# An eight-batch decoder layer: a reordered attention stage, with its three normalisations on ScalarE

## The chip, the cores and the metric

The kernel runs on one NeuronCore of a Trainium2 chip. The metric is the device time of one execution in microseconds (us). Five engines work side by side and wait for each other through semaphores: TensorE (PE), VectorE (DVE), ScalarE (ACT), GpSimd (POOL) and SyncE (SP), the last of which only starts transfers.

## What is computed

One pre-norm decoder layer over x of 8 x 256 x 256, in float32: a retention block, a cross attention of 16 heads with rotary positions, and a mixture of 8 experts of which each token takes two. Cut to what matters:

```python
x = x + retention(layernorm(x))      # (Q K^T * decay) V, out transposed
x = x + xattn(layernorm(x), ctx)     # rope, causal softmax, 16 heads
x = x + experts(layernorm(x))        # top 2 of 8 by a gate

def layernorm(x, eps=1e-05):
    m, v = mean(x), var(x)           # over the last 256
    return (x - m) / sqrt(v + eps)
```

## The kernel before

**Two parts.** The first part does everything up to the gate for one batch of 256 tokens after the other; it writes x after both attentions to the output and scatters a record per token and expert choice (its normalised row, its number, its weight) into `xs`. The second part, the expert loop, goes through `xs` in 39 slots of 128 records, multiplies, and adds to the output by indirect transfers.

**The first part is a pipeline of three stages.** Each engine runs `body(s1, s2, s3)` once per round: s1 is the newest batch, s2 the one before it, s3 the one before that. s1 does the first layernorm (ln1), the retention, the second layernorm (ln2), and the q and k of the cross attention; s2 the scores, the softmax and the weighted values; s3 the output projection, the third layernorm (ln3), the gate, the ranking and the records. There are ten rounds; in the first and second and in the last two some stages are missing, and the six between are full (a loop of three turns with two rounds in each).

**The order is written out by hand**, once for each engine, as the list of steps in its `body`. An engine works its list strictly from the top; a step that waits holds up what stands behind it on that engine. A semaphore's name is the step that raises it: `xn`, `x1n` and `x2n` are the normalised tiles of ln1, ln2 and ln3.

**Steps on TensorE** (names as in the code): transposes `ctxT`, `xnT`, `x2nT`, `x1nT`; products `k`, `vc`, `qT`, `v`, `q`; `proj`, the output projection of s3; the scores s0 to s5 of s2 (`scores`), of which VectorE takes the maxima (`maximum`), `maxima_transposed` (mT), the scores again less their maxima, e0 to e5 (`shifted_scores`), which ScalarE exponentiates and GpSimd masks; `weighted_values` pv0 and pv1; `retention_scores` (aT) and `retention` (oT); `split_pairs` (kst, qst), transposes of the rotated k and q.

**Banks.** s0 to s5, mT, e0 to e5, pv0 and pv1 take turns in two places of PSUM, so s3 waits until the maximum of s1 is made, and the next round's s0 until `attention(0)` of this round has read pv0.

**A layernorm** runs over four engines: VectorE makes mean and variance (`statistics`, L1110 and L1116), GpSimd adds epsilon and takes the power -0.5 (`deviation`, L368 and L370), VectorE subtracts the mean and multiplies (`normalise`, L1124, two instructions of 128x256), TensorE transposes (L700), ScalarE copies out of PSUM (L481).

**The end of s3**: `ranking` on VectorE, `records` (L1191 to L1206), which ends with `dest_i`, the rows to scatter to; GpSimd then starts four indirect transfers, one by one (L414). On GpSimd, the next round's `deviation` of ln1 stands behind them. `attention(g)` (L1164, L1165) divides the weighted values on VectorE.

Of the kernel before, what the change touches and what calls it, by code (L numbers as in the profile page):

```python
# [17 lines left out]
P = 128  # L18
B, T, D = 8, 256, 256
TB = T // P  # L20
# [76 lines left out]
def build(nc, x, ctx, pos, w_q, w_k, w_v, wq, wk, wv, wo, wo_b, gate_w, w1, w3, w2, out):  # L97
# [3 lines left out]
    with ExitStack() as stack:  # L101
# [51 lines left out]
        ve, ve3, power = sb2("ve", [P, TB]), sb("ve3", [P, TB]), sb("power", [P, TB])  # L153
        xn, xnT = sb2("xn", [P, TB, D]), sb2("xnT", [P, KB, T])
# [71 lines left out]
        for n in ("ln1", "ln2", "ln3"):  # L226
            for part in ("st", "ag", "ve", "rs"):
                sem(f"{n}_{part}")
# [90 lines left out]
        def _(pool):  # L319
# [43 lines left out]
            def deviation(name, bt, mv, var, out_):  # L363
# [6 lines left out]
                nc.gpsimd.tensor_tensor(out_[:], var[:], power[:], ALU.pow).then_inc(S[name + "_rs"], 1)  # L370
# [12 lines left out]
            def body(s1, s2, s3):  # L383
                if s1:
                    deviation("ln1", s1, ag[s1.par], ve[s1.par], rs[s1.par])
                if s3:
                    deviation("ln3", s3, ag3, ve3, rs3)
# [6 lines left out]
                if s1:  # L394
                    deviation("ln2", s1, ag[s1.par], ve[s1.par], rs[s1.par])
# [72 lines left out]
        def _(act):  # L468
# [13 lines left out]

            def flat(t):
                return t.rearrange("p k t -> p (k t)")
# [37 lines left out]
            def body(s1, s2, s3):  # L522
                if s1:
                    copy_out("ctxT", s1, flat(ctxT[s1.par][:]), KB * T, "ctxT_sb")

# [17 lines left out]
                if s1:  # L543
                    round_turned(s1, "k")
                    copy_out("qT", s1, flat(qT[s1.par][:]), KB * T, "qT_sb")
                    copy_out("v", s1, flat(v[s1.par][:]), TB * D, "v_sb")
                if s2:
# [11 lines left out]
                if s2:  # L559
                    exp(s2, 0)  # L560
                    exp(s2, 1)
                    exp(s2, 2)
# [98 lines left out]
        def _(pe):  # L661
# [194 lines left out]
            def body(s1, s2, s3):  # L856
# [21 lines left out]
                if s2:  # L878
                    scores(s2, 3)
# [6 lines left out]
                if s2:  # L886
                    scores(s2, 4)
# [4 lines left out]
                if s2:  # L892
                    scores(s2, 5)
                if s1:
                    rows("v", s1, xnT[s1.par], wmat["WV"])
                if s2:
                    maxima_transposed(s2)
                if s1:
                    retention_scores(s1)
                    pe.wait_ge(S["k_lo"], s1.c)  # L900
                    split_pairs("kst0", s1)
                    split_pairs("kst1", s1)
                if s3:
# [5 lines left out]
                if s1:  # L909
                    retention(s1)  # L910
# [133 lines left out]
        def _(dve):  # L1044
# [74 lines left out]
            def normalise(name, bt, src, mv, r, dsts, done_name):  # L1119

                dve.wait_ge(S[name + "_rs"], bt.c)
                for dst in dsts:
                    for j in range(TB):
                        last = V.tensor_scalar(dst[:, j, 0:D], src[:, j, :], mv[:, j, 0:1], r[:, j:j + 1], ALU.subtract, ALU.mult)  # L1124
                last.then_inc(S[done_name], 1)

# [61 lines left out]
            def records(bt):  # L1188

                dve.wait_ge(S["ex"], bt.c)  # L1190
# [228 lines left out]
```

## Time and profile before

| | |
|---|---|
| median of 3 runs | 773.03 us (770.15 to 774.16) |
| the profiled execution | 777.55 us, its span 776.0 us |
| TensorE busy | 647.1 us, 83% of the span |
| VectorE busy | 442.3 us, 57% |
| ScalarE busy | 276.1 us, 36% |
| GpSimd busy | 213.2 us, 27% |

The span is the profiled stretch of one execution; the execution's own time is 1.55 us longer. Busy times count instructions at work, waits are not in them. The first part of the kernel takes about the first 400 us, the expert loop the rest.

### The profile page before, as it was taken

Reading aid. Unit: us, or ns where it says so; the run is one execution under the profiler, and the core shown is the slowest. Engines: PE = TensorE matmul, PEld = TensorE weight load, DVE = VectorE, ACT = ScalarE, POOL = GpSimd, SP = SyncE. Lnnn points to the kernel's source line nnn. Section 1 sums busy time; section 2 is a strip of 40 time slices with the busy share of each in tenths; the row PEclk is TensorE's granted clock in tenths of the full one; section 3 lists DMA queues with packets and bytes.
Section 4 is the critical chain, followed back from the end, with each engine's and each line's share of the span. In section 5 each row is a group of like instructions: output and inputs, shape, how many; then the busy total and the mean of one; then the engine's idle time right before and its main releaser. Section 6 shows DMA issues by size and latency. Waiting matters only on the chain.

```text
span 776.0 us, 20121 instructions
## 1 busy us (share of the span) xinstructions
PE 647.1 (83%) x7712; PEld 525.7 (68%) x7713; DVE 442.3 (57%) x817; ACT 276.1 (36%) x322; POOL 213.2 (27%) x267
## 2 busy tenths in 40 slices
PE   5678889788888889787518999999999899999994
PEld 4555656555565656554317898888888798889883
DVE  6254767677685867676755454544635455653331
ACT  2334343432524343463005352434325143432220
POOL 5102224141323424143331123132222313222222
PEclk9978989989898989987758999999999999999998
DMA  8200010000101000000443343341514225121110
GB/s 284 69 0 28 2 41 30 32 24 15 39 27 41 27 14 27 14 21 22 145 148 134 83 130 89 104 113 34 177 34 136 77 64 157 20 37 27 27 31 9
DMA packets 32196, 49.18 MB, mean 63 GB/s; under 512 B 4288, under 2 KB 25664, under 8 KB 32160
## 3 DMA queue, kind: packets, MB, share of 16 engines
q1 hardware_dynamic: 20192, 31.87, 12.0%
q0 software_dynamic: 9216, 14.19, 9.0%
q10 hardware_dynamic: 2752, 2.63, 1.0%
q8 instruction: 23, 0.38, 0.2%
q14 instruction: 13, 0.11, 0.0%
HBM read 36.93 MB, written 12.67 MB: 64 GB/s over the span
## 4 chain that ended last, share of the span: by engine, by line
PE 54%; DVE 22%; issue 9%; DMA 4%; POOL 4%; ACT 4%; DVEq 1%; ACTq 1%; POOLq 1%; SPq 0%
PE psum L970 19%; PE psum L981 12%; PE psum L709 7%; DMA out_dram<-x,meta 3%; DVE m L1157 3%; DVE wsplit L1213 3%; PE psum L799 2%; PE psum L700 2%; DVE xn L1124 2%; PE psum L718 2%; DVE st L1110 2%; DVE rden L1164 2%; ACT wsplit L519 2%; PE psum L817 1%; POOL rs L370 1%
## 5 line engine op out<-in xcount | busy, mean ns | idle before, releaser
L970 PE MATMUL psum<-v,wsplit 128*128 128x128 f16 x2496 | 145.1, 220 | 0.4 <-issue 0.3
L970 PEld LDWEIGHTS psum<-v,wsplit 128*128 128x128 f16 x2496 | 142.6, 98 | 1.8 <-issue 0.9
L1332 DVE TENSOR_TENSOR est<-psum,est 128x1024 f32<-128x1024 f32 x39 | 47.7, 1223 | 116.0 <-PE psum L970 115.9
L439 POOL DMA_INDIRECT out_dram<-x,meta x39 | 65.9, 1689 | 126.1 <-DVE x L1373 117.4
L981 PE MATMUL psum<-wsplit,KS 128*128 128x256 f16 x624 | 72.5, 273 | 12.5 <-issue 8.2
L593 ACT ACTIVATE est<-psum 128x1024 f32<-128x1024 f32 x39 | 39.9, 1024 | 109.9 <-PE psum L970 109.9
L981 PEld LDWEIGHTS psum<-wsplit,KS 128*128 128x128 f16 x624 | 58.9, 98 | 24.9 <-issue 18.4
L970 PE MATMUL psum<-xn,wsplit 128*128 128x128 f16 x1248 | 73.5, 221 | 2.4 <-DVE est L1332 1.2
L970 PEld LDWEIGHTS psum<-xn,wsplit 128*128 128x128 f16 x1248 | 71.7, 99 | 4.7 <-issue 4.5
L1213 DVE SCALAR_TENSOR_TENSOR wsplit<-raw_w,wsplit 128x2048 f32 (+1 forms) x24 | 54.2, 2288 | 21.9 <-ACT wsplit L519 14.9
L433 POOL DMA_DIRECT2D xrec<-xs x41 | 23.7, 579 | 149.7 <-issue 146.1
L495 ACT ACTIVATE wsplit<-psum 128x1024 f32<-128x1024 f32 x48 | 48.9, 1023 | 39.0 <-PE psum L782 38.9
L1157 DVE TENSOR_REDUCE m<-psum 128x4 bf16<-128x1024 f32 (+1 forms) x48 | 57.0, 1214 | 6.0 <-PE psum L765 5.8
L329 POOL TENSOR_SCALAR_AFFINE_SELECT wsplit<-wsplit 128x512 f32<-128x512 f32 (+1 forms) x48 | 38.8, 821 | 59.7 <-ACT wsplit L495 59.7
L519 ACT ACTIVATE wsplit<-raw_w 128x2048 f32 (+1 forms) x24 | 44.8, 1905 | 11.9 <-PE psum L981 9.1
L368 POOL TENSOR_SCALAR ve<-ag 128x2 f32<-128x2 f32 x24 | 5.3, 223 | 159.1 <-DVE ag L1116 159.0
L600 ACT ACTIVATE KS<-est 128x1024 f16<-128x1024 f32 x26 | 27.4, 1053 | 59.7 <-DVE est L1332 59.7
L1336 DVE TENSOR_TENSOR KS<-est,KS 128x1024 f16<-128x1024 f32 x26 | 31.8, 1224 | 22.5 <-ACT KS L600 22.5
L981 PE MATMUL psum<-wsplit,QS 128*128 128x256 f16 x312 | 37.8, 280 | 6.4 <-issue 4.1
L414 POOL DMA_INDIRECT xs<-rec_,dest_i x32 | 33.6, 1050 | 30.9 <-DVE dest_i L1206 23.6
L981 PEld LDWEIGHTS psum<-wsplit,QS 128*128 128x128 f16 x312 | 30.3, 100 | 13.4 <-issue 9.4
L799 PE MATMUL psum<-wsplit,vpad 128*32 128x128 f32 (+1 forms) x512 | 35.7, 347 | 3.3 <-ACT wsplit L495 3.1
(211 smaller groups left out, 1027.0 us busy)
## 6 DMA issues: line engine op xcount, KB each, us to landing
raw_w<-in_L_ffn_w_dram SPq DMA_DIRECT2D x24, 1024.0 KB, 5.4
xrec<-xs POOLq DMA_DIRECT2D x42, 130.0 KB, 2.4
cin<-in_ctx_dram SPq DMA_DIRECT2D x8, 256.0 KB, 2.8
xin<-in_x_dram SPq DMA_DIRECT2D x8, 256.0 KB, 3.0
out_dram<-x ACTq DMA_DIRECT2D x8, 256.0 KB, 2.3
out_dram<-x,meta POOLq DMA_INDIRECT x39, 3.8
xs<-padrec ACTq DMA_DIRECT2D x4, 130.0 KB, 2.7
xs<-padrec SPq DMA_DIRECT2D x4, 130.0 KB, 2.9
```

The costliest lines, as they stand in the source:

```text
L329: return nc.gpsimd.affine_select(out=t, in_=t, pattern=pattern, compare_op=op, fill=fill, base=base_, channel_multiplier=cm)
L439: pool.indirect_dma_start(out=out_rows, out_offset=bass.IndirectOffsetOnAxis(ap=meta[k % UNROLL][:, 0:1].bitcast(U32), axis=0), in_=yw[k % ...
L495: nc.scalar.activation(dst, src, ACT.Exp, scale=SCALE).then_inc(exp_ready[u], 1)
L519: nc.scalar.activation(dst, raw_w[:, at], ACT.Copy, scale=WSCALE).then_inc(S["up_hi" if part < UP_PARTS else "down_hi"], 1)
L593: nc.scalar.activation(su[:], ring[2 * k % TURNS][:, :], ACT.Silu, scale=1.0 / WSCALE).then_inc(S["su"], 1)
L709: last = nc.tensor.matmul(r[:, j * D:(j + 1) * D], lhs[:, k, j * P:(j + 1) * P], w[:, k, :], start=(k == 0), stop=(k == KB - 1))
L799: last = nc.tensor.matmul(r[o:o + QUAD, at + kb * P:at + T], value, exps[:, e0:e0 + T - kb * P], start=(i == 0 and kb == 0 and at == 0), s ...
L970: last = nc.tensor.matmul(r[:, f * P:(f + 1) * P], w, rows_[:, kb, :], start=(kb == 0 and n == 0), stop=(kb == KB - 1 and n == 2))
L981: last = nc.tensor.matmul(ring[3][:, BANK:BANK + D], rows_[:, f, :], w, start=(f == 0 and n == 0), stop=(f == FB - 1 and n == 2))
L1157: V.tensor_reduce(dst, place(f"s{u}", bt.par).rearrange("p (o i k) -> p o i k", o=2, k=nk), AX.X, ALU.max).then_inc(S["m"], 1)
L1213: V.scalar_tensor_tensor(lo, raw_w[:, at], WSCALE, hi, ALU.mult, ALU.subtract).then_inc(S["up_split" if part < UP_PARTS else "down_split"], 1)
L1332: V.tensor_tensor(h[:], ring[(2 * k + 1) % TURNS][:, :], su[:], ALU.mult).then_inc(S["h"], 1)
```

## The change

Three things change in the first part; the expert loop is as before.
- `normalise` goes from VectorE to ScalarE: `activation(Identity)` with a scale and a bias for each row, out = r * x + shift. GpSimd's `deviation` makes the shift, -mean * r, with two more instructions behind the power; `_rs` is raised by the second of them. On ScalarE ln1 stands behind the copy of `ctxT`, ln3 behind the copy of `v`, and ln2 between the second and the third exponential.
- TensorE's order: s3 goes behind `qT`, s4 behind `proj`, s5 behind `v`, the transposed maxima behind the retention scores, and the retention product ahead of the transposes of x2n and of e0.
- VectorE's order: the k remainder goes ahead of the fourth maximum, the fifth maximum behind the statistics of ln3, and `attention(0)` ahead of `records`. `records` waits for the earlier scatters by itself now.

```diff
@@ build: new tiles and semaphores
+        shift, shift3 = sb2("shift", [P, TB]), sb("shift3", [P, TB])
-            for part in ("st", "ag", "ve", "rs"):
+            for part in ("st", "ag", "ve", "pow", "rs"):
@@ gpsimd
-            def deviation(name, bt, mv, var, out_):
+            def deviation(name, bt, mv, var, out_, bias_):
...
-                nc.gpsimd.tensor_tensor(out_[:], var[:], power[:], ALU.pow).then_inc(S[name + "_rs"], 1)
+                nc.gpsimd.tensor_tensor(out_[:], var[:], power[:], ALU.pow).then_inc(S[name + "_pow"], 1)
+                nc.gpsimd.tensor_scalar(bias_[:], mv[:, :, 0], -1.0, None, ALU.mult).then_inc(S[name + "_pow"], 1)
+                pool.wait_ge(S[name + "_pow"], 2 * bt.c)
+                nc.gpsimd.tensor_tensor(bias_[:], bias_[:], out_[:], ALU.mult).then_inc(S[name + "_rs"], 1)
@@ scalar
+            def normalise(name, bt, src, r, bias_, dst, done_name):
+                act.wait_ge(S[name + "_rs"], bt.c)
+                for j in range(TB):
+                    last = nc.scalar.activation(dst[:, j, :], src[:, j, :], ACT.Identity, bias=bias_[:, j:j + 1], scale=r[:, j:j + 1])
+                last.then_inc(S[done_name], 1)
...
                     copy_out("ctxT", s1, flat(ctxT[s1.par][:]), KB * T, "ctxT_sb")
+                    normalise("ln1", s1, xin[s1.par], rs[s1.par], shift[s1.par], xn[s1.par], "xn")
...
                     copy_out("v", s1, flat(v[s1.par][:]), TB * D, "v_sb")
+                if s3:
+                    act.wait_ge(S["scattered"], 16 * TOPK * TB * s3.b + 16)
+                    normalise("ln3", s3, x2, rs3, shift3, x2n, "x2n")
...
                     exp(s2, 1)
+                if s1:
+                    normalise("ln2", s1, x1[s1.par], rs[s1.par], shift[s1.par], xn[s1.par], "x1n")
+                if s2:
                     exp(s2, 2)
@@ tensor (the same steps, moved)
                     scores(s2, 2)
-                if s2:
-                    scores(s2, 3)
...
                     columns("qT", s1, wmat["WQ"], xnT[s1.par])
                 if s2:
-                    scores(s2, 4)
+                    scores(s2, 3)
...
                     rows("proj", s3, atT, wmat["woT"])
                 if s2:
+                    scores(s2, 4)
+                if s1:
+                    rows("v", s1, xnT[s1.par], wmat["WV"])
+                if s2:
                     scores(s2, 5)
                 if s1:
-                    rows("v", s1, xnT[s1.par], wmat["WV"])
+                    retention_scores(s1)
                 if s2:
                     maxima_transposed(s2)
                 if s1:
-                    retention_scores(s1)
...
                     split_pairs("kst1", s1)
+                    retention(s1)
...
                     shifted_scores(s2, 0)
-                if s1:
-                    retention(s1)
@@ vector (normalise and its three calls go; the wait of ln3 goes to ScalarE and into records)
-                    normalise("ln1", s1, xin[p1], ag[p1], rs[p1], [xn[p1]], "xn")
                     rotate(s1, "k")
...
                     maximum(s2, 2)
+                if s1:
+                    remainder(s1, "k")
+                if s2:
                     maximum(s2, 3)
-                if s1:
-                    remainder(s1, "k")
-                if s2:
-                    maximum(s2, 4)
...
                     statistics("ln3", s3, x2, st3, ag3)
                 if s2:
+                    maximum(s2, 4)
                     maximum(s2, 5)
...
-                    dve.wait_ge(S["scattered"], 16 * TOPK * TB * s3.b + 16)
-                    normalise("ln3", s3, x2, ag3, rs3, [x2n], "x2n")
...
-                    normalise("ln2", s1, x1[p1], ag[p1], rs[p1], [xn[p1]], "x1n")
...
                     remainder(s1, "q")
+                if s2:
+                    attention(s2, 0)
                 if s3:
                     records(s3)
                 if s2:
-                    attention(s2, 0)
                     attention(s2, 1)
```

On TensorE, in a full round, behind the v product: L808 is the transposed maxima, L817 the retention scores, L746 the split transposes of k, L700 the transposes of x2n, L777 and L782 the step e0, and L828 to L831 the retention product. Before:

```order
L808 MATMUL psum<-ident_b,m 128x128 x2
L817 MATMUL psum<-qT,xnT 128x256 x2
L817 MATMUL psum<-qT,xnT 128x128 x2
L746 MATMUL psum<-ident_h,split 128x128 x16
L700 MATMUL psum<-ident,x2n 128x128 x4
L777 MATMUL psum<-QS,KS 128x256 x4
L782 MATMUL psum<-mT,minus 128x256 x4
L828 MATMUL psum<-a,v 128x128
L829 MATMUL psum<-a,v 128x128
L831 MATMUL psum<-a,v 128x128
L828 MATMUL psum<-a,v 128x128
L829 MATMUL psum<-a,v 128x128
```

After, L837 being the retention scores, L828 the maxima, L766 the split transposes, L848 to L851 the retention product, L720 the transposes of x2n and L797 the begin of e0:

```order
L837 MATMUL psum<-qT,xnT 128x256 x2
L837 MATMUL psum<-qT,xnT 128x128 x2
L828 MATMUL psum<-ident_b,m 128x128 x2
L766 MATMUL psum<-ident_h,split 128x128 x16
L848 MATMUL psum<-a,v 128x128
L849 MATMUL psum<-a,v 128x128
L851 MATMUL psum<-a,v 128x128
L848 MATMUL psum<-a,v 128x128
L849 MATMUL psum<-a,v 128x128
L851 MATMUL psum<-a,v 128x128
L720 MATMUL psum<-ident,x2n 128x128 x4
L797 MATMUL psum<-QS,KS 128x256 x4
```

The maxima come behind the retention scores, and the transposes of x2n and e0, which stood ahead of the retention product, now stand behind it.

On VectorE, at the end of a full round, behind the q remainder: records, and the first of the two attentions (L1164, L1165), with the semaphores that each row waits for. Before:

```order
L1191 TENSOR_SCALAR wf<-ex 128x2 [waits ex]
L1192 RECIPROCAL wf<-wf 128x2 [waits ex1]
L1193 COPY rec_<-wf 128x2 [waits w_first]
L1194 TENSOR_TENSOR rec_<-wf,ex 128x2
L1197 COPY rec_<-tok 128x2 x2
L1201 TENSOR_TENSOR posn<-psum,base 128x16 [waits pre_ps]
L1203 TENSOR_TENSOR base<-base,psum 128x8 [waits posn]
L1204 TENSOR_TENSOR sp<-selc,posn 128x32
L1205 TENSOR_REDUCE dest<-sp 128x4 [waits sp]
L1206 CAST dest_i<-dest 128x4 [waits dest]
L1164 RECIPROCAL rden<-psum 128x256 [waits pv0_ps,base]
L1165 TENSOR_TENSOR atT<-psum,rden 128x256 [waits rden0]
```

After, with L1176 and L1177 for the attention:

```order
L1176 RECIPROCAL rden<-psum 128x256 [waits pv0_ps]
L1177 TENSOR_TENSOR atT<-psum,rden 128x256 [waits rden0]
L1205 TENSOR_SCALAR wf<-ex 128x2 [waits scattered]
L1206 RECIPROCAL wf<-wf 128x2 [waits ex1]
L1207 COPY rec_<-wf 128x2 [waits w_first]
L1208 TENSOR_TENSOR rec_<-wf,ex 128x2
L1211 COPY rec_<-tok 128x2 x2
L1215 TENSOR_TENSOR posn<-psum,base 128x16 [waits pre_ps]
L1217 TENSOR_TENSOR base<-base,psum 128x8 [waits posn]
L1218 TENSOR_TENSOR sp<-selc,posn 128x32
L1219 TENSOR_REDUCE dest<-sp 128x4 [waits sp]
L1220 CAST dest_i<-dest 128x4 [waits dest]
```

The first attention, which waits for pv0, stands ahead of the records, and with it of dest_i, for which GpSimd's scatters wait.

## Rows read from the trace of the kernel before

**Rows 1.** Windows: stretch, length, busy us (instructions) by engine, PE clock, DMA share.
```profile
89.00:348.00 259.00, 219.19 (x2183) 150.34 (x2181) 186.10 (x385) 102.69 (x128) 82.93 (x113) 0.90 0.08 26
402.00:776.00 374.00, 334.61 (x4760) 310.26 (x4760) 175.78 (x233) 131.96 (x140) 90.44 (x82) 0.97 0.30 79
```

**Rows 2.** Chain that ended last, by time: start us, us, engine and line.
```profile
89.06 0.77 DVE st L1110 x2
...
347.99 3.50 DVE m L1157 x3
```

**Rows 3.** Timeline from a projection on: start us, us, instruction, idle before and releaser.
```profile
229.30 1.89 PE L709 MATMUL psum<-woT,atT 128*128 128x256 f32 x8
...
234.36 0.28 PE L808 MATMUL psum<-ident_b,m 128*128 128x128 bf16 x2 [0.80 <-DVE m L1157]
...
237.40 0.66 PE L700 MATMUL psum<-ident,x2n 128*128 128x128 f32 x4 [0.47 <-DVE x2n L1124]
...
238.63 0.49 PE L828 MATMUL psum<-a,v 128*128 128x128 f32 x2
...
240.28 0.69 DVE L1260 TENSOR_TENSOR x<-psum,xin 128x512 f32<-128x512 f32 x1 [2.93 <-PE psum L831]
...
244.73 0.66 PE L700 MATMUL psum<-ident,xn 128*128 128x128 f32 x4 [2.20 <-DVE xn L1124]
...
245.43 0.60 ACT L481 ACTIVATE xnT<-psum 128x512 f32<-128x512 f32 x1 [1.83 <-PE psum L700]
...
246.40 3.78 PE L709 MATMUL psum<-wqT,xnT 128*128 128x256 f32 x8
```

**Rows 4.** Timeline, the same round's end and the next projection.
```profile
253.42 1.23 DVE L1144 TENSOR_TENSOR split<-turned,split 128x1024 f16<-128x1024 f32 x1 [1.12 <-ACT split L506]
...
255.57 1.27 POOL L403 TENSOR_TENSOR x<-x,bias 128x512 f32<-128x512 f32 x1
...
255.85 1.02 DVE L1193 COPY rec_<-wf 128x2 f32<-128x2 f32 x1
...
257.71 0.17 DVE L1206 CAST dest_i<-dest 128x4 uint32<-128x4 f32 x1
...
257.75 0.64 PE L799 MATMUL psum<-wsplit,vpad 128*32 128x256 f32 x8
...
259.58 0.42 DVE L1165 TENSOR_TENSOR atT<-psum,rden 128x256 f32<-128x256 f32 x1
...
260.49 0.66 PE L700 MATMUL psum<-ident,cin 128*128 128x128 f32 x4
...
262.62 0.96 POOL L414 DMA_INDIRECT xs<-rec_,dest_i  x1 [0.30 <-issue]
...
266.55 0.66 PE L700 MATMUL psum<-ident,xn 128*128 128x128 f32 x4
...
269.67 0.39 PE L760 MATMUL psum<-KS,QS 64*128 64x256 f16 x4 [1.82 <-DVE m L1157]
...
272.60 1.89 PE L709 MATMUL psum<-woT,atT 128*128 128x256 f32 x8
```

**Rows 5.** Windows within that round, columns as in rows 1.
```profile
229.00:242.00 13.00, 11.73 (x102) 8.96 (x98) 6.81 (x15) 5.79 (x8) 2.09 (x4) 1.00 0.06 20
246.00:255.00 9.00, 8.87 (x68) 5.23 (x68) 5.24 (x15) 4.24 (x6) 1.87 (x3) 0.50 0.00 0
```

**Rows 6.** By line: ns min/median/max and first, last start; or busy, mean ns.
```profile
L1124 DVE TENSOR_SCALAR xn<-x,ag,rs x16: 407/712/715, 36.9 to 329.6; 128x256 f32<-128x256 f32 x16
...
L1191 DVE TENSOR_SCALAR wf<-ex x8: 169/1056/1057, 123.7 to 394.8; 128x2 f32<-128x2 f32 x8
...
L370 POOL TENSOR_TENSOR rs<-ve,power 128x2 f32<-128x2 f32 x24 | 17.2, 717 | 2.0
...
L585 ACT ACTIVATE v<-psum 128x256 f16<-128x256 f32 x27 | 9.9, 366 | 14.6 <-PE psum L952 14.6
...
L368 POOL TENSOR_SCALAR ve<-ag 128x2 f32<-128x2 f32 x24 | 5.3, 223 | 159.1 <-DVE ag L1116 159.0
```

More of the change, by code:

```diff
@@ L384, in body @@
                 if s1:
-                    deviation("ln1", s1, ag[s1.par], ve[s1.par], rs[s1.par])
+                    deviation("ln1", s1, ag[s1.par], ve[s1.par], rs[s1.par], shift[s1.par])
                 if s3:
-                    deviation("ln3", s3, ag3, ve3, rs3)
+                    deviation("ln3", s3, ag3, ve3, rs3, shift3)
                     pool.wait_ge(S["consts"], 1)
@@ L394, in body @@
                 if s1:
-                    deviation("ln2", s1, ag[s1.par], ve[s1.par], rs[s1.par])
+                    deviation("ln2", s1, ag[s1.par], ve[s1.par], rs[s1.par], shift[s1.par])
                 if s2:
@@ L892, in body @@
                 if s2:
-                    scores(s2, 5)
+                    scores(s2, 4)
                 if s1:
@@ L896, in body @@
                 if s2:
+                    scores(s2, 5)
+                if s1:
+                    retention_scores(s1)
+                if s2:
                     maxima_transposed(s2)
                 if s1:
-                    retention_scores(s1)
                     pe.wait_ge(S["k_lo"], s1.c)
@@ L1117, in statistics @@
                 last.then_inc(S[name + "_ag"], 1)
[L1119 to L1125, printed above, removed]
             def rotate(bt, name):
@@ L1190, in records @@
                 dve.wait_ge(S["ex"], bt.c)
+                dve.wait_ge(S["scattered"], 16 * TOPK * TB * bt.b + 16)
                 then(V.tensor_scalar(w_first[:], ex[:], 1.0, None, ALU.add), "ex1", bt.c)
@@ L1235, in body @@
                     maximum(s2, 2)
-                    maximum(s2, 3)
                 if s1:
@@ L1239, in body @@
                 if s2:
-                    maximum(s2, 4)
+                    maximum(s2, 3)
                 if s3:
@@ L1253, in body @@
                     V.tensor_tensor(a[p1][:], place("aT", p1)[:, 0:T + P], decay[:], ALU.mult).then_inc(S["a_sb"], 1)
-                if s3:
-                    dve.wait_ge(S["scattered"], 16 * TOPK * TB * s3.b + 16)
-                    normalise("ln3", s3, x2, ag3, rs3, [x2n], "x2n")
                 if s1:
```

## The prediction

> **What bounds the kernel now.** I read busy time and clock by stretch first. The second half, from 402 us to the end, is the expert loop: TensorE is busy for 334.61 of 374 us at a granted clock of 0.97, and the change touches nothing there [rows 1]. The change acts in the attention stage, and nearly all of it in the six full rounds from 89 to 348 us, where TensorE is busy for 219.19 of 259 us at a clock of 0.90 [rows 1]. The chain of waits names the start of the third round, 89.06 us, and of the ninth, 347.99 us [rows 2], so a full round takes 258.93 / 6 = 43.2 us. No engine fills it. The round is a loop of waits, so what I price is that loop.
>
> I take one round apart, from one projection to the next, and cut it at the starts of four TensorE steps.
> - Leg A, from the end of the projection (229.30 + 1.89 = 231.19) to the transposes of the second normalised tile (244.73): 13.54 us [rows 3]. TensorE waits in it 0.80 us for the last maximum, 0.47 us for x2n and 2.20 us for xn [rows 3].
> - Leg B, from there to the end of the q product (246.40 + 3.78 = 250.18): 5.45 us [rows 3].
> - Leg C, from there to the transposes of the next batch's first normalised tile (266.55): 16.37 us [rows 4].
> - Leg D, from there to the end of the next projection (272.60 + 1.89 = 274.49): 7.94 us, with 1.82 us of waiting for a maximum [rows 4].
>
> Together 43.3 us, an ordinary round.
>
> The clock is the second thing to see. At 229 to 242 us it is granted in full (2.4 GHz); after the idle 2.20 us it is half (1.2 GHz) for 246 to 255 us, while TensorE is busy all the time [rows 5]. The q product takes 3.78 us then; the projection, with the same eight matmuls, takes 1.89 us at full clock [rows 3]. A wait of 2 us thus costs about as much again behind it. The waits of 0.80 and 0.47 us brought no fall [rows 3, 5].
>
> **What the change does, leg by leg.**
>
> Leg A. TensorE now runs s4 behind the projection (about 0.6 us more in this leg), and s5 and the retention scores ahead of the transposed maxima, so that the last maximum is made during the retention scores: two maxima, of 1.17 us each (three take 3.50) [rows 2], start 1.9 us behind the projection (0.7 us for x2 and 1.2 for its statistics) and end near 4.4 us, when the retention scores end too; I leave 0.1 of the 0.80 us. The retention product moves ahead of the x2n transposes and e0, which together take 238.63 - 237.40 = 1.23 us, and of the 0.47 us of waiting before them [rows 3]. Before, the residual add started at 240.28 us, 9.09 us behind the projection's end [rows 3]. Now: 9.09 + 0.6 - 0.70 - 1.23 - 0.47 = 7.3 us.
>
> From that add to the transposes takes 4.45 us now (240.28 to 244.73) [rows 3]. VectorE's two normalising instructions, 0.712 us each [rows 6], leave it: 1.35 us for the pair, overlapped. What comes in has three parts. GpSimd makes a negated mean, like its other tensor_scalar at 0.223 us, a hand-over of about 0.08, and a product of 2 columns, which no row shows: at least the 0.223 us of a tensor_scalar and at most the 0.717 us of the power with the same shapes [rows 6]. I take 0.25, as nothing but the power itself explains why that one is long. Then ScalarE makes two instructions of 128x256: at least 0.366 us each, as its plain copy of that size [rows 6], and at most 0.6, as its copy of 512 columns [rows 3]; I take 0.8 us for the pair. Sum: 4.45 - 1.35 + 0.55 + 0.8 = 4.45 us. So the move to ScalarE is paid for by what it saves, and the transposes start at 7.3 + 4.45 = 11.75 us.
>
> What changes is what TensorE has to do in those 4.45 us: e1, the gate and e2, 2.4 us before (4.45 + 0.1 less 2.2), and now x2n's transposes and e0 as well, 3.6 us. The wait falls from 2.20 to about 0.85 us, close to the waits that brought no fall. x2n no longer matters: ScalarE has it about 4.5 us behind the projection, and it is wanted at 7.3. The third exponential, which now queues behind the normalisation, delays the copy of the transposes by about 0.25 us.
>
> Leg B. Transposes 0.66, hand-overs and the 0.6 us copy with that 0.25: 1.6 us; then the q product at full clock, 1.89. That makes 3.5 us, against 5.4 if the clock falls again.
>
> Leg C. VectorE ends the q remainder 4.47 us after the q product (253.42 + 1.23 - 250.18) [rows 4]. Then attention(0), now first: from dest_i at 257.88 to 259.58 + 0.42 it is 2.1 us here [rows 4], say 2.2; pv0 is done by then at full clock. Records follow. They take 257.88 - 254.65 = 3.2 us now [rows 4], of which two tiny instructions take 1.06 (the median) and 1.02 us [rows 4, 6]. The first takes 0.169 us at its shortest [rows 6]; the second ran beside GpSimd's bias add, which began at 255.57 us [rows 4]. Behind attention(0) that add is nearly over, so I take off 0.89 and, for the second, 0.85, and leave 0.1 for what remains of it: 1.6 us, and dest_i lands at 8.3 us, against 7.7 before (257.88). From dest_i to the end of the four scatters is 5.7 us (263.58) [rows 4], since they are issued by GpSimd one by one, and the next batch's deviation is queued behind them there: about 1.05 us for its two instructions (0.223 and 0.717 with a hand-over) [rows 6], 0.55 for the two new ones, 0.85 on ScalarE, 0.05. That is 8.2, so the transposes start at 16.5 us; I take 16.6. Before: 16.37. TensorE finishes the work ahead of them at about 14.3 us: pv1 follows the remainder by some 1.1 us of split transposes and takes 2.7 (257.75 to 260.49), so it ends near 8.3, and from ctxT to these transposes lie 6.06 us here (260.49 to 266.55), nearly all work [rows 4]. So this wait grows to about 2.2 us, the size that brought the half clock in leg A.
>
> The Trainium skill, "SBUF — State Buffer", section on the shared port pair, says that VectorE and GpSimd take that pair in turn, each for a whole instruction, and that ScalarE has ports of its own. The 0.712 us median against 0.407 us at the shortest of the same VectorE instruction [rows 6] agrees; by that rule nothing of GpSimd holds the normalisations on ScalarE.
>
> Leg D. VectorE no longer normalises ahead of the k rotation, so the maximum that TensorE waited 1.82 us for is ready early, and only two score steps' worth of work changes places. What is left: transposes and their copy 1.5 us, the qT product 1.8, s3 0.6, the projection 1.89: 5.75 us at full clock. After a wait of 2.2 us I expect a fall here; at half clock about 5.4 us of that work is TensorE's own, and with half clock over half of its full length it takes 2.7 us more: 8.4 us.
>
> Sum per round: 11.75 + 3.5 + 16.6 + 8.4 = 40.2 us, against 43.3: 3.1 us, six times, 18.5 us. Outside the six rounds I count +0.6 for the first round's longer chain, -0.9 for the second's earlier retention product, +0.8 for the records behind attention(0) in the last but one and +0.7 for the last round's chain, +1.2 us together. Net -17.3 us. The profiled execution took 777.55 us, so 760.2; the median of the runs shown is 773.03, 4.5 lower, and on that scale 755.7, say **756 us**.
>
> The Trainium skill, "ScalarE: Activation LUTs", section on what a table load costs, adds about 93 ns for each per-row operand of an activation, and its rules for authors tell to leave adds and multiplies to VectorE. No row here has such an activation. By its figures the pair would take about 1.0 us and not 0.8, an estimate, and the sum some 2.5 us less gain.
>
> **The rivals.**
> - *No fall at all.* The clock stays whole in leg D too: 37.6 us a round, 5.7 x 6 = 34 us off, 740 us. For it: behind its 1.82 us wait the projection of this round took 1.89 us, full speed, 3 us later [rows 4]. Against it: the longer wait.
> - *Both falls.* The wait of 0.85 us in leg A turns out longer (a dear ScalarE pair, the product at 0.72) and the clock falls there as it does now: leg B 5.4, pv0 later and leg C 17.2: 42.8 us, 0.5 x 6 less 1.2 us, 771 us: no change.
> - *Slower: the scatters.* attention(0) waits for pv0 on VectorE, and records, the scatters and the next deviation are queued behind it. With a half clock in leg B pv0 ends as late as it does here, 6.5 us after the q product, attention(0) at 8.7, and if records keep their 3.2 us, dest_i comes at 11.9 and the transposes at 20.1. The round is 11.75 + 5.4 + 20.1 + 8.4 = 45.7 us, 2.4 x 6 + 1.2 us more, and the time 789. It decides from the point where dest_i lands later than about 11.4 us after the q product (8.3 and the 3.1 us of gain).
> - *It does nothing:* the loop is held by something that I do not see, such as a bank read late; 773 us. The buffers and their order are as before, which speaks against.
>
> **How the numbers follow.** My forecast, one fall in leg D: 0.48, range 750 to 766. No fall: 0.20. Both falls: 0.16. Scatters: 0.12. Nothing: 0.04. Two in ten left out gives 739 to 775. Below 0.5% (4 us) this kernel's measurement can tell nothing from no change. Faster takes the first two and a part of the third: 0.73; same 0.14; slower 0.13.
>
> **What would show it.** In the profile after: a residual add about 7.3 us behind the projection's end; a wait of under 1.2 us before the second transposes and a q product of 1.9 us; records of about 1.6 us; a first-normalisation wait of about 2 us and a half clock behind it; no wait for a maximum at s3. The prediction is wrong if the q product still takes 3.8 us, if ScalarE's pair takes over 1.2 us, or if dest_i lands past 11.4 us.

## The result, and the profile after

The changed kernel takes 767.24 us (763.04 to 772.12, 20 runs) against 771.19 us (767.09 to 775.21, 20 runs): ratio 0.9952, 95% interval 0.9929 to 0.9974. That is 4 us where 17 were forecast: the interval lies below 1, but by the prediction's own bound of 0.5% it counts as no change. The ratios here and below leave out executions over 1.5% above the fastest of their kernel, which is one in all, of the ninth experiment, still in the median given there. The profiled execution took 764.07 us, its span 762.5.

I cut each of the five rounds between the first six projections of the loop as the prediction cut one of them, the fourth. Means over the five, us:

| | A | B | C | D | round |
|---|---|---|---|---|---|
| before | 13.55 | 5.62 | 15.63 | 8.55 | 43.35 |
| forecast | 11.75 | 3.5 | 16.6 | 8.4 | 40.2 |
| after | 11.90 | 5.34 | 17.42 | 7.41 | 42.08 |

Leg A came as forecast. Leg B missed by 1.84 us and C by 0.8; D gave 1.0 back. The first part ends with the first transposes of the expert loop, at 407.35 us before and 398.90 after: 8.45 us less in the two profiled executions. The expert loop, which is the same code, took 368.6 and 363.6 us in them, so 5 of the 13.5 us between the two profiles are not the change's.

The windows answer to [rows 1] and [rows 5]: the five rounds, the expert loop, leg A of the fourth round, the stretch behind it, and leg D.

```profile
96.65:307.07 210.42, 184.34 (x1828) 128.15 (x1829) 134.08 (x290) 96.58 (x135) 78.83 (x125) 0.89 0.09 29
393.00:762.50 369.50, 332.73 (x4760) 309.37 (x4760) 176.26 (x234) 132.03 (x140) 87.25 (x82) 0.98 0.30 80
224.00:236.00 12.00, 10.39 (x103) 7.91 (x104) 8.43 (x24) 8.22 (x12) 5.21 (x12) 1.00 0.22 66
236.00:246.00 10.00, 9.36 (x124) 6.38 (x123) 4.33 (x8) 5.05 (x8) 3.83 (x5) 0.83 0.00 0
256.00:262.00 6.00, 4.41 (x20) 2.97 (x22) 3.36 (x4) 3.11 (x5) 0.33 (x2) 0.72 0.00 0
```

Before, TensorE fell to half clock once in a round, behind the second transposes, and in two of the five again in leg D (9.35 and 9.58 us there, 7.94 in the others). After, it falls twice in every round: behind the second transposes (0.83 over 236 to 246 us) and behind the next batch's first ones (0.72 over 256 to 262).

Legs A and B of the fourth round in the timeline, answering to [rows 3]:

```profile
221.56 1.89 PE L729 MATMUL psum<-woT,atT 128*128 128x256 f32 x8
...
227.26 1.09 ACT L492 ACTIVATE x2n<-x,shift,rs 128x256 f32<-128x256 f32 x2 [0.79 <-POOL shift L375]
...
227.87 0.28 PE L828 MATMUL psum<-ident_b,m 128*128 128x128 bf16 x2
...
230.28 0.60 PE L720 MATMUL psum<-ident,x2n 128*128 128x128 f32 x4
...
230.48 0.69 DVE L1269 TENSOR_TENSOR x<-psum,xin 128x512 f32<-128x512 f32 x1 [2.03 <-PE psum L851]
...
232.78 0.72 POOL L372 TENSOR_TENSOR rs<-ve,power 128x2 f32<-128x2 f32 x1
...
233.59 0.23 POOL L373 TENSOR_SCALAR shift<-ag 128x2 f32<-128x2 f32 x1
...
233.90 0.27 POOL L375 TENSOR_TENSOR shift<-shift,rs 128x2 f32<-128x2 f32 x1
...
234.21 1.09 ACT L492 ACTIVATE xn<-x,shift,rs 128x256 f32<-128x256 f32 x2 [0.70 <-POOL shift L375]
...
235.35 0.66 PE L720 MATMUL psum<-ident,xn 128*128 128x128 f32 x4 [1.53 <-ACT xn L492]
...
236.74 3.68 PE L729 MATMUL psum<-wqT,xnT 128*128 128x256 f32 x8
```

The maxima and x2n are waited for no more, and the residual add starts 7.03 us behind the projection's end (223.45), not 9.09. But from the add to the second transposes it takes 4.87 us instead of 4.45, TensorE stands idle 1.53 us of it, and the q product still takes 3.68.

Legs C and D, answering to [rows 4]:

```profile
245.15 1.76 DVE L1176 RECIPROCAL rden<-psum 128x256 f32<-128x256 f32 x1 [0.26 <-PE psum L819]
...
246.94 0.42 DVE L1177 TENSOR_TENSOR atT<-psum,rden 128x256 f32<-128x256 f32 x1
...
247.28 0.16 DVE L1205 TENSOR_SCALAR wf<-ex 128x2 f32<-128x2 f32 x1
...
247.67 0.17 DVE L1207 COPY rec_<-wf 128x2 f32<-128x2 f32 x1
...
248.68 0.17 DVE L1220 CAST dest_i<-dest 128x4 uint32<-128x4 f32 x1
...
253.60 0.96 POOL L419 DMA_INDIRECT xs<-rec_,dest_i  x1 [0.30 <-issue]
...
254.63 0.23 POOL L370 TENSOR_SCALAR ve<-ag 128x2 f32<-128x2 f32 x1
...
254.94 0.72 POOL L372 TENSOR_TENSOR rs<-ve,power 128x2 f32<-128x2 f32 x1
...
255.75 0.39 POOL L373 TENSOR_SCALAR shift<-ag 128x2 f32<-128x2 f32 x1
...
256.22 0.20 POOL L375 TENSOR_TENSOR shift<-shift,rs 128x2 f32<-128x2 f32 x1
256.45 1.09 ACT L492 ACTIVATE xn<-xin,shift,rs 128x256 f32<-128x256 f32 x2 [5.93 <-POOL shift L375]
...
257.59 1.11 PE L720 MATMUL psum<-ident,xn 128*128 128x128 f32 x4 [2.43 <-ACT xn L492]
...
261.97 0.39 PE L780 MATMUL psum<-KS,QS 64*128 64x256 f16 x4
...
262.52 1.89 PE L729 MATMUL psum<-woT,atT 128*128 128x256 f32 x8
```

dest_i lands at 248.85, 8.43 us behind the end of the q product (240.42). The deviation starts without a wait right behind the last scatter: the scatters set leg C, through GpSimd. s3 (L780 at 261.97) waits for no maximum.

The new instructions, and the first one of the records, by line (ns min/median/max; first and last start), answering to [rows 6]:

```profile
L492 ACT ACTIVATE xn<-x,shift,rs x16: 583/593/601, 34.7 to 318.3; 128x256 f32<-128x256 f32 x16
...
L1205 DVE TENSOR_SCALAR wf<-ex x8: 157/157/169, 121.1 to 386.3; 128x2 f32<-128x2 f32 x8
```

### The profile page after: what moved, and what is told of

It reads as the page before. It is cut to its first block, busy times and chain, and to the rows that moved or that the text cites. A ratio compares the mean times of both kernels' runs of the same rounds, so it can differ in the third digit from the quotient of the medians.

```text
span 762.5 us, 20189 instructions
## 1 busy us (share of the span) xinstructions
PE 642.0 (84%) x7712; PEld 523.5 (69%) x7713; DVE 412.0 (54%) x769; ACT 299.4 (39%) x370; POOL 224.3 (29%) x315
## 4 chain that ended last, share of the span: by engine, by line
PE 66%; DVE 11%; issue 7%; ACT 6%; POOL 6%; DMA 2%; ACTq 1%; DVEq 1%; POOLq 0%
PE psum L990 24%; PE psum L1001 14%; PE psum L729 8%; PE psum L819 5%; PE psum L738 3%; POOL xs L419 2%; DVE wsplit L1227 2%; PE psum L720 2%; DVE rden L1176 2%; ACT xn L492 2%; PE psum L766 2%; POOL rs L372 2%; PE psum L785 1%; PE psum L780 1%; DVE st L1130 1%
## 5 line engine op out<-in xcount | busy, mean ns | idle before, releaser
L444 POOL DMA_INDIRECT out_dram<-x,meta x39 | 62.1, 1593 | 130.4 <-DVE x L1381 122.3
L419 POOL DMA_INDIRECT xs<-rec_,dest_i x32 | 36.1, 1128 | 38.8 <-DVE dest_i L1220 31.4
L720 PE MATMUL psum<-ident,xn 128*128 128x128 f32 x64 | 15.0, 378 | 30.6 <-ACT xn L492 30.6
```

The lines of the kernel that those rows point to most:

```text
L419: pool.indirect_dma_start(out=xs, out_offset=bass.IndirectOffsetOnAxis(ap=dest_i[:, col:col + 1], axis=0), in_=rec[c][:, j, :], in_offset= ...
L444: pool.indirect_dma_start(out=out_rows, out_offset=bass.IndirectOffsetOnAxis(ap=meta[k % UNROLL][:, 0:1].bitcast(U32), axis=0), in_=yw[k % ...
```

## The experiments

Two theories stood after the result. One: the change lost its gain to half clocks, since a shorter wait still brings one in leg B and the longer wait of leg C a second one. The other: the gain went into longer work, above all ScalarE's normalisation. Legs are means of the five rounds of each profiled execution; the clock is that granted over the same five rounds; 772.5 to 773.0 us was the kernel before beside all timed runs from the first to the tenth. Line numbers are those of each kernel.

| | A | B | C | D | round | clock | us |
|---|---|---|---|---|---|---|---|
| before | 13.55 | 5.62 | 15.63 | 8.55 | 43.35 | 0.90 | 771.2 |
| after | 11.90 | 5.34 | 17.42 | 7.41 | 42.08 | 0.89 | 767.2 |
| 1 order alone | 11.73 | 5.72 | 16.95 | 6.62 | 41.02 | 0.88 | 763.0 |
| 2 ScalarE alone | 13.41 | 5.79 | 16.61 | 6.12 | 41.93 | 0.90 | 769.5 |
| 3 after, records first | 11.90 | 5.72 | 16.52 | 5.71 | 39.86 | 0.91 | 752.9 |
| 4 after, both waits overfilled | 13.35 | 3.28 | 19.53 | 5.66 | 41.82 | 0.99 | 773.0 |
| 5 as 3, one wait filled | 12.11 | 3.46 | 16.45 | 5.71 | 37.73 | 0.99 | 741.1 |
| 6 after, both waits filled | 12.05 | 3.48 | 17.38 | 5.71 | 38.61 | 0.99 | 753.2 |
| 7 after, scatter wait on GpSimd | 11.91 | 5.33 | 17.42 | 7.39 | 42.04 | 0.89 | 765.5 |
| 8 as 1, records first | 11.89 | 5.13 | 15.61 | 5.72 | 38.34 | 0.93 | 742.5 |
| 9 as 8, one wait filled | 12.18 | 4.04 | 15.53 | 5.71 | 37.46 | 0.96 | 734.9 |
| 10 before, one wait filled | 13.54 | 3.33 | 15.47 | 9.46 | 41.81 | 0.96 | 759.1 |

**1. The order alone**: the changed kernel with the normalisations back on VectorE, where they stood.

```diff
-                    normalise("ln1", s1, xin[s1.par], rs[s1.par], shift[s1.par], xn[s1.par], "xn")
+                    normalise_v("ln1", s1, xin[p1], ag[p1], rs[p1], [xn[p1]], "xn")
...
```

> The new orders of TensorE and VectorE, with the three normalisations still made by VectorE (behind the first maximum, behind the decayed scores, behind the statistics of ln2) and GpSimd's two extra instructions gone. Theory 1 (the order brings the gain; ScalarE's pair of 1.14 us and GpSimd's 0.67 us lengthen the two chains and give a part of it back): the wait chain from the residual add to the second transposes falls from 4.90 to 4.5 us, leg C from 17.4 to about 16.4, and the time is 3 to 9 us below the changed kernel's 767, 758 to 764 us. Theory 3 (the move to ScalarE brings the gain, by emptying VectorE ahead of the maxima): at least 771 us, since the k rotation again waits behind the first normalisation.

Measured: 762.99 us, ratio 0.9836 (0.9782 to 0.9891). The order gives leg A its 1.8 us without ScalarE. Leg C grows by 1.3 us in the mean, but not evenly. In three rounds it is 16.2 to 16.4 us, 0.8 above four of the five rounds before (15.3 to 15.6), as `dest_i` lands 8.6 us behind the end of the q product and not 7.7. In the other two it is 18.0 us: TensorE is at half clock from 272.9 to 283.0 us in one of them, pv0 is read 6.6 us behind the q product (277.71) and `dest_i` lands 10.3 behind it.

```profile
284.34 1.76 DVE L1173 RECIPROCAL rden<-psum 128x256 f32<-128x256 f32 x1 [2.16 <-PE psum L808]
...
287.88 0.17 DVE L1217 CAST dest_i<-dest 128x4 uint32<-128x4 f32 x1
```

That is the chain of the prediction's third rival, the scatters, in two rounds of five. Of the 1.8 us by which the changed kernel's leg C grew, the order makes about 0.8.

**2. ScalarE alone**: the changed kernel with TensorE's and VectorE's order of before, `normalise` on ScalarE.

```diff
                 if s3:
                     records(s3)
                 if s2:
+                    attention(s2, 0)
                     attention(s2, 1)
...
```

> The old orders of TensorE and VectorE, with the three normalisations on ScalarE. Theory 1: the chain to the second transposes grows from 4.49 to 4.9 us, leg C by about 0.9, and only the wait for the maximum ahead of s3 (1.82 us in leg D) goes: 43.1 us a round against 43.35, the time of the kernel before within 3 us, 768 to 774 us. Theory 3: at most 767 us.

Measured: 769.49 us, ratio 0.9958 (0.9928 to 0.9988). Leg C is 1.0 us longer than before, with the order of before: that much the pair on ScalarE and its shift cost there. Leg D is 2.4 us shorter: the wait of 1.82 us for the maximum ahead of s3 is gone, since no normalisation stands ahead of it on VectorE, and no half clock falls there in any of the five rounds.

**3. Records first**: of the changed kernel only one step is put back.

```diff
-                if s2:
-                    attention(s2, 0)
                 if s3:
                     records(s3)
                 if s2:
+                    attention(s2, 0)
                     attention(s2, 1)
```

> The changed kernel with records ahead of attention(0) again. Theory 1 (leg C is the way from dest_i through four scatters and GpSimd's deviation): dest_i comes 0.7 us earlier, the first transposes too, in each of six rounds, and the last scatters earlier as well: 4 to 6 us less than the changed kernel, about 762 us. Rival (the early attention is what helps, as it frees the bank of s0): the waits ahead of s0 and s1 come back, and the time is 2 to 4 us above the changed kernel's, 770 us.

Measured: 752.91 us, ratio 0.9731 (0.9691 to 0.9771): 14 us from one moved step, where 4 to 6 were expected. Leg C loses only 0.9 us a round; 1.7 are leg D's, where the clock stays whole, which I had not counted on. TensorE's wait ahead of the first transposes, 2.4 to 3.4 us in the changed kernel, is 0.4 to 1.5 us here. A part of it lies some 7 us earlier, ahead of s0, which waits 0.5 to 0.9 us for `attention(0)` in four of the rounds: the wait that the rival named came back, but the time fell. Leg B keeps its fall. Both pairs of transposes in one round, what follows them, and s0 between:

```profile
228.27 1.11 PE L720 MATMUL psum<-ident,xn 128*128 128x128 f32 x4 [1.53 <-ACT xn L492]
...
230.39 3.50 PE L729 MATMUL psum<-wqT,xnT 128*128 128x256 f32 x8
...
243.77 0.40 PE L780 MATMUL psum<-KS,QS 64*128 64x128 f16 x8 [0.81 <-DVE atT L1177]
...
250.44 0.66 PE L720 MATMUL psum<-ident,xn 128*128 128x128 f32 x4 [1.41 <-ACT xn L492]
...
254.26 1.89 PE L729 MATMUL psum<-woT,atT 128*128 128x256 f32 x8
```

A wait of 1.53 us has half clock behind it and one of 1.41 us has none.

**4. Both waits overfilled**: dummy products on TensorE ahead of both transposes, 12 ahead of the first and 6 ahead of the second.

```diff
+                    if s2:
+                        r = unit("x1nT", s1)
+                        for n in range(6):
+                            nc.tensor.matmul(r[:, 0:T], wmat["WV"][:, 0, 0:P], wmat["WV"][:, 0, :], start=True, stop=True)
                     pe.wait_ge(S["x1n"], s1.c)
                     transposes("x1nT", s1, xn[s1.par])
```

> The changed kernel with matmuls of no use in TensorE's two waits: 12 of 128x256 float32 ahead of the first transposes, 6 ahead of the second, written to the bank that the transposes overwrite. Theory 1 (both waits drop the clock to half, and the q and qT products pay for it): the q product takes 1.89 and not 3.7 us, leg B falls from 5.3 to 3.5, leg D from 7.4 to about 5.8, some 3.4 us in each of six rounds: 747 to 752 us. Rival (the rounds are bound by the chain over VectorE, GpSimd and ScalarE, and a slow product is hidden in it): no change, 765 to 769 us.

Measured: 772.97 us, ratio 0.9998 (0.9969 to 1.0028). The filling outlasted the waits, and legs A and C grew by 1.4 and 2.1 us. But the clock is granted at 0.99, B falls to 3.28 and D to 5.66: the half clocks come from these two waits. The filling had to be cut.

**5. Records first, and the one wait left filled**, with three dummy products.

```diff
+                        for n in range(3):
```

> The third run's kernel (records ahead of attention(0)) with three dummy products of 128x256 in float32 on TensorE ahead of the second transposes, in place of the idle 1.53 us there; each takes about 0.46 us by the run with both fillings. Nothing is computed with them. Theory 1 (the half clock behind that wait is what leg B lost): leg A stays at 11.9 us, B falls from 5.7 to 3.3, C stays at 16.5, D at 5.7, 37.4 us a round against 39.9; time about 738 us. Rival (the filling only shifts the loss: the q product at full speed is waited for elsewhere, or the next wait drops the clock in its stead): B 3.3 but C longer by the same 2 us, as leg C is set by pv0, ranking or the scatters; time 750 to 754 us.

Measured: 741.1 us, ratio 0.9584 (0.9548 to 0.962). B 3.46 and C unchanged, against the rival. The filling, the transposes without a wait, and the q product at full speed:

```profile
223.44 1.56 PE L941 MATMUL psum<-WV 128*128 128x256 f32 x6
225.03 0.66 PE L720 MATMUL psum<-ident,xn 128*128 128x128 f32 x4
...
226.42 1.99 PE L729 MATMUL psum<-wqT,xnT 128*128 128x256 f32 x8
```

**6. The changed kernel, both waits filled, not outlasted**: three and six dummy products.

> The changed kernel with half the filling of the fourth run: three dummy products ahead of the second transposes (1.4 us for the wait of 1.53) and six ahead of the next batch's first ones (2.75 us for a wait of up to 3.4). Theory 1 (both half clocks follow from these two waits, and the fourth run lost its gain only because its filling outlasted the waits): leg A 11.9, B 3.3, C 17.4, D 5.7, 38.3 us a round against 42.1, time about 746 us. Rival (a filled TensorE gives nothing back, since the loop is set by VectorE and GpSimd): the round stays within 1 us of 42, time 762 to 772 us.

Measured: 753.19 us, ratio 0.9734 (0.9695 to 0.9773). The round is 38.61 us where 38.3 were expected; the profiled expert loop was a long one, 373.2 us, and the time lies 7 us above the expectation. So the half clocks alone cost the changed kernel 14 us. Leg C stays at 17.4 us: its length is the work's, not the clock's.

**7. The wait for the scatters on GpSimd** in place of ScalarE.

```diff
+                    pool.wait_ge(S["scattered"], 16 * TOPK * TB * s3.b + 16)
+                    nc.gpsimd.tensor_tensor(spare[:], power[:], power[:], ALU.mult)
...
-                    act.wait_ge(S["scattered"], 16 * TOPK * TB * s3.b + 16)
                     normalise("ln3", s3, x2, rs3, shift3, x2n, "x2n")
```

> The changed kernel with the wait for the earlier scatters moved from ScalarE (ahead of the third normalisation, with v's and q's copies behind it) to GpSimd, behind the deviation, where a product of 128x2 into a tile of its own carries it. Theory 1 (the wait ends late in the last round alone, by about 2 us): the third normalisation of the last round starts 2 us sooner behind its shift, the six full rounds stay at 42.1 us, time about 2 us less, 765 us, hard to tell from no change. Rival (ScalarE is held by the scatters in the full rounds too, and this is what makes the second transposes late): leg A falls below 11.5 us and the time by over 4 us.

Measured: 765.51 us, ratio 0.9905 (0.987 to 0.9939), 1.7 us below the changed kernel's median; the intervals overlap. The rounds are unchanged. What moved is the last batch's x2n, here in the changed kernel and then in this one:

```profile
376.41 0.20 POOL L375 TENSOR_TENSOR shift<-shift,rs 128x2 f32<-128x2 f32 x1
378.58 0.60 ACT L492 ACTIVATE x2n<-x,shift,rs 128x256 f32<-128x256 f32 x1 [22.45 <-DMA xs<-rec_,dest_i]
```

```profile
375.74 0.19 POOL L376 TENSOR_TENSOR shift<-shift,rs 128x2 f32<-128x2 f32 x1
375.97 0.60 ACT L494 ACTIVATE x2n<-x,shift,rs 128x256 f32<-128x256 f32 x1 [20.26 <-POOL shift L376]
```

From the shift's end, x2n starts 1.97 us later in the changed kernel and 0.04 us later here. It is a loss of the last round alone.

**8. The order with records first, VectorE's normalisations**: the first experiment with the edit of the third.

> The order without ScalarE's normalisations (they stay on VectorE) and with records ahead of attention(0), so that beside the third run it tells what the move to ScalarE is worth once records come first. Theory 1 (ScalarE's pair with its shift costs 0.4 us in leg A and 0.9 in leg C, and frees VectorE's maxima ahead of s3 and s4, which matter only when TensorE does not wait anyway): A 11.5 to 11.7, B 5.7, C 15.9, D 5.9 to 6.5, 39.0 to 39.8 us a round, time 747 to 753 us, level with the third run or better. Rival (the move to ScalarE is what carries the third run's gain, as it ends the wait for a maximum at s3): D 7.5 or more, 40.8 us or more a round, time 759 us or more.

Measured: 742.49 us, ratio 0.9604 (0.9562 to 0.9646), 10 us below the third experiment. The rival falls: D is 5.72 without ScalarE. Leg A is level (TensorE's part 0.4 us longer, the chain 0.4 shorter), C 0.9 us shorter, and B 0.6, as the half clock lasts a shorter time in three of the rounds. One round in the timeline, from the second transposes to the next batch's first ones:

```profile
224.07 0.67 PE L709 MATMUL psum<-ident,xn 128*128 128x128 f32 x4 [1.12 <-DVE xn L1133]
...
225.75 3.78 PE L718 MATMUL psum<-wqT,xnT 128*128 128x256 f32 x8
...
243.95 0.23 POOL L370 TENSOR_SCALAR ve<-ag 128x2 f32<-128x2 f32 x1 [1.01 <-DVE ag L1125]
...
244.26 0.72 POOL L372 TENSOR_TENSOR rs<-ve,power 128x2 f32<-128x2 f32 x1
...
245.81 0.66 PE L709 MATMUL psum<-ident,xn 128*128 128x128 f32 x4
```

From the power's end (244.98) to the transposes it is 0.83 us here; in the third experiment it is 1.78 (248.66 to 250.44), and that is the 0.9 of leg C. In this round the deviation waits 1.01 us for VectorE's statistics. In three of the five it starts right behind the last scatter, as in the changed kernel, but 0.7 to 0.9 us sooner behind the q product. And a wait of 1.12 us is still followed by half clock.

**9. The fastest version**: the eighth with two dummy products ahead of the second transposes.

> The eighth run's kernel (the order, normalisations on VectorE, records ahead of attention(0)) with two dummy products of 128x256 in float32 on TensorE, 0.92 us, in the idle 1.12 us ahead of the second transposes. Theory 1: that wait is the last one with a half clock behind it, B falls from 5.1 to 3.4 us, A 11.9, C 15.5, D 5.7, 36.5 us a round against 38.3, time about 731 us, 10 us below the filled version with ScalarE's normalisations (741.1). Rival (with the pair on VectorE leg C is bound by VectorE behind the q product, so the two microseconds come back as a wait there): C 17 us, time 740 to 743 us.

Measured: 734.88 us, ratio 0.9486 (0.944 to 0.9532). C stays, so the rival falls. In three of the five rounds the clock still dropped, in two of them over the filling itself, which then lasted longer than the wait:

```profile
220.66 2.08 PE L930 MATMUL psum<-WV 128*128 128x256 f32 x4
222.53 1.06 PE L709 MATMUL psum<-ident,xn 128*128 128x128 f32 x4
...
224.38 1.99 PE L718 MATMUL psum<-wqT,xnT 128*128 128x256 f32 x8
```

Hence a round of 37.46 us where 36.5 were expected.

**10. The kernel before, its wait filled**: four dummy products, nothing else changed.

> The kernel before with four dummy products of 128x256 in float32 on TensorE, 1.85 us, in the idle 2.20 us ahead of the second transposes, and nothing else changed. Theory 1 (that wait's half clock costs leg B alone about 2 us in each round, before as after): A 13.55, B 5.6 to 3.4, C 15.6, D 7.5 to 8.5, 40.0 to 41.1 us a round against 43.3, time 753 to 760 us: more than the whole change gave. Rival (the half clock of before is hidden, since the loop is held by ranking, the scatters and VectorE, so that C grows by what B loses): time 769 to 773 us.

Measured: 759.09 us, ratio 0.9822 (0.9784 to 0.9859), so the filling alone gives 14 us, more than the whole change. B falls to 3.33; D grows to 9.46, where a half clock now falls in four of the five rounds behind the waits for maxima. The rival falls.

**11 and 12. The changed kernel again, unaltered, with a profile**, since its executions lie at about 765 and about 770 us.

> The changed kernel again, unaltered, for a second profile: its executions lie at about 765 us (mean granted clock 0.919) and about 770 us (0.905), and the profiled one was of the first kind. Theory 1 (the waits ahead of the two transposes are of a length at which the clock falls in some rounds and not in others, and the executions of about 770 us have more such rounds): where this execution is one of 770 us, the first expert transposes come about 5 us later than 398.9 us, with longer legs B or D in some rounds, and the expert loop takes 364 us as before. Rival (the 5 us are the expert loop's own): first expert transposes at 399 us, expert loop 368 to 370 us.

> The same once more, since one execution may fall on either of the two kinds. Theory 1: as said of the run before it, a longer first part goes with a lower mean clock. Rival: the first part stays at 399 us in both, and the expert loop varies.

Measured: 772.04 and 764.39 us. The second repeats the first profile (first expert transposes 399.29 us, rounds 42.09). In the first they come at 405.32 us, 6.4 later, the expert loop takes 365.1 us, and legs B and D are 5.79 and 7.72: the longer time lies in the first part, against the rival. The five rounds by windows:

```profile
98.71:313.27 214.56, 188.75 (x1827) 130.19 (x1829) 134.08 (x290) 96.89 (x135) 78.61 (x125) 0.86 0.09 29
```

The clock is 0.86 there against 0.89. The same waits, to 0.1 us, bring more or less half clock from one execution to the next. So the profiled execution of the result is one of the better ones, that of the kernel before (777.55 us) lies above all its 20 timed runs, and the medians' difference is smaller than that of the profiles.

## Why the prediction was wrong, step by step

- **Leg A, TensorE's order**: held. Residual add 7.0 us behind the projection (7.3 forecast), x2n ready 4.9 us behind it (4.5), no wait left for the maxima.
- **Leg A, the price of the normalisation**: mis-sized. The pair takes 1.09 us and a hand-over of 0.05 (0.8 forecast); from the power's end to the shift's it is 0.67 (0.55). The chain is 4.87 us instead of 4.45, and TensorE has 3.34 us of work in it instead of 3.6.
- **Leg B, the step that failed**: "The wait falls from 2.20 to about 0.85 us, close to the waits that brought no fall." It fell to 1.53 us (the chain was 0.42 us longer and TensorE's work in it 0.26 shorter than forecast), half clock follows in every round, the q product takes 3.6 to 3.8 us, and leg B is 5.34 us instead of 3.5. Over six rounds that is 11.0 us, as much as the whole miss of the round (42.08 less 40.2, times six, 11.3). Experiments 5 and 6 show it: with the wait filled, B is 3.5. The step also took the length of a wait as what decides. Experiment 3 has 1.41 us without a fall and experiment 8 has 1.12 us with one. So a wait of 0.85 us, had it come, might have kept the fall too; no run has one in this place.
- **Leg C**: the records were right (1.57 us, dest_i at 8.43 against 8.3), the four scatters too (5.71 us). The deviation, the shift and ScalarE behind them took 0.5 more than forecast, hence 17.2 in this round. Against the kernel before, two things make it longer: `dest_i` lands 0.7 to 0.9 us later behind the q product, and from the power's end to the transposes it is 1.8 to 2.0 us where it was 0.83. What I had not asked is whether `attention(0)` needed to stand ahead: it delays the records, and with them the scatters and the deviation queued behind them. Experiments 3 and 8 against the changed kernel and against those three rounds of 1: 0.8 to 0.9 us of C, and the fall in D.
- **Leg D**: the wait (2.43 us in this round, 2.2 forecast) and the half clock behind it came, and no maximum is waited for. I priced the half clock at 2.7 us; it cost 1.7 (7.41 less the 5.71 of experiment 3).
- **Outside the five rounds** the profiled executions show this: the changed kernel is 3.5 us ahead at the end of the first of the six projections (96.65 against 100.11), 9.8 at the last (307.07 against 316.84), 13.2 when the next x2 is added (340.90 against 354.09) and 8.45 at the first expert transposes. So 4.7 us go back in the last two rounds, 2 of them to the scatter wait of experiment 7; I had 1.5 for these rounds. On the scale of the profiles the forecast was 760.2 us and 764.07 came, which looks near; but the first part gained 8.45 us where 17.3 were forecast, and 5 us came from the expert loop, by luck.
- **The rivals**: "both falls" is what happened. Its legs were 5.4, 17.2 and 42.8 us a round, measured 5.34, 17.42 and 42.08; its 771 us stand against 767. Of the two conditions named for it the dear ScalarE pair came, the dear product did not (0.20 to 0.27 us). It had 0.16. The scatters' rival did not come in the changed kernel: pv0 was read 4.7 to 4.9 us behind the slow q product, not the 6.5 of the round that I had read, which is at half clock up to 255 us [rows 5]. It came in two of five rounds of experiment 1, where the half clock lasts as long, so that it stayed away here is no merit of the order.

The Trainium skill, "ScalarE: Activation LUTs", section "What ACT_TABLE_LOAD costs", gives an activation 186 ns and 0.833 ns per element, with 93 ns more for each per-row operand: by that an estimate of 585 ns for each of the two. The trace shows 583 to 601 ns for ln2's. The prediction's 1.0 us for the pair was low; it took 1.09. That page of the Trainium skill has a rule for authors to leave adds and multiplies to VectorE; it is borne out here by experiments 3 and 8, 752.9 against 742.5 us, and by 5 and 9, 741.1 against 734.9.

The Trainium skill, "SBUF — State Buffer", section "Who interferes with whom", has one port pair that VectorE and GpSimd hold in turn, and ports of its own for ScalarE. The trace agrees: ScalarE's normalisations of ln2 lie between 583 and 601 ns, where VectorE's took between 407 and 715 [rows 6]. The steadier engine gained nothing, since 2 x 0.712 us overlapped in 1.35 and the new way takes 0.67 + 1.14.

What stays open: what about a wait of 1.1 to 1.5 us brings the half clock in one place and not in another, and why the same waits bring more of it in one round, or one execution, than in the next. Experiment 10 has it too: the wait of 1.82 us ahead of s3 is in all five rounds, before and here, and half clock follows it in two before and in four here. And experiment 8 was not split further, so which of the moved steps on TensorE gives leg A its 1.8 us was not tried.

## What to carry to other kernels

A shorter wait of TensorE is sure to be worth its own length only. The half clock behind it went where the wait was filled, and in leg D where it fell from 2.4 to 3.4 us down to 0.4 to 1.5; it stayed in leg B at 1.53 and 1.12. So price it as kept until a run shows otherwise. Before a step is put ahead of another, ask what the one put back starts: here the records release four transfers on GpSimd, behind which the next round's first step is queued. An operation moved to an idle engine is paid for on the chain, where it was shorter on the busy one.

## What the runs showed of the hardware

- Dummy products in an idle 2 us ahead of the transposes made the kernel before 14 us faster: no result of theirs is read.
- Half clock followed waits of 1.12 and 1.53 us, not only of 2.20; waits of 1.41 and 1.46 us elsewhere in the round (experiment 3) had none behind them.
- The indirect scatters of 0.96 us lasted 2.96, 1.89 and 1.90 us in the last but one round, at 366 to 374 us, where the DMA engines were busy for a share of 0.62 with weights for the expert loop among the rest; why was not tried.
- On GpSimd a product of 128x2 takes 0.20 to 0.27 us, where the power of the same shape takes 0.72. Two tiny instructions of the records took 0.16 and 0.17 us with nothing at work on GpSimd beside them, and 1.06 and 1.02 before [rows 4, 6], the first beside a mask of 128x1024, the second beside the bias add.
